# Edgeless rows of a two-layer graph network: x + b2 formed by TensorE in PSUM instead of by VectorE, chunks dealt 6, 18, 38, 18

**Profiler page.** One profiled execution on the slowest core, in us unless ns is written; L12 is line 12 of the kernel. 1 busy time (PEld: TensorE's weight loads), 2 busy tenths in 40 slices (PEclk: granted clock), 3 DMA queues, 4 the chain that ended last, 5 costly groups with the idle time before them and its releaser, 6 DMA issues. The chain is left out here.

```text
span 4016.2 us, 38903 instructions
## 1 busy us (share of the span) xinstructions
PE 1053.4 (26%) x3174; PEld 663.8 (17%) x3174; DVE 3194.9 (80%) x13787; ACT 1848.5 (46%) x7050; POOL 2351.0 (59%) x2372
## 2 busy tenths in 40 slices
PE   0010100003312552333300331153443343132321
PEld 0000000001102441111100110143343111122221
DVE  7875755279979998999978997897887687887875
ACT  0001224027760226777730775176666587155553
POOL 7747747767720007777711774277777675267776
PEclk9999555556655655666655665566666555555555
DMA  2214420055510114444303451022222343334332
GB/s 58 62 38 122 135 79 1 8 175 147 146 45 15 57 57 111 121 121 120 110 16 157 140 147 51 26 97 96 95 92 93 121 153 114 31 70 72 74 75 47
DMA packets 131745, 350.67 MB, mean 87 GB/s; under 512 B 49389, under 2 KB 53102, under 8 KB 129848
## 3 DMA queue, kind: packets, MB, share of 16 engines
q0 software_dynamic: 75264, 127.10, 15.5%
q1 hardware_dynamic: 54816, 214.97, 14.8%
q10 hardware_dynamic: 1560, 7.68, 0.5%
HBM read 183.43 MB, written 169.17 MB: 88 GB/s over the span
## 5 line engine op out<-in xcount | busy, mean ns | idle before, releaser
L1189 POOL DMA_INDIRECT big<-sums,s_dstart_i x392 | 375.0, 957 | 261.3 <-POOLq L1112 136.5
L1029 POOL DMA_INDIRECT big<-hidden,src_start_i x196 | 187.4, 956 | 381.3 <-POOLq L1265 321.9
L985 DVE TENSOR_TENSOR_SCAN big<-psum,big 128x99 f32<-128x99 f32 x1300 | 331.5, 339 | 35.4 <-ACT big L959 35.2
L2116 POOL DMA_INDIRECT v_y<-mixed,dst_start_i x196 | 188.0, 959 | 158.7 <-POOLq L937 92.5
L1790 POOL DMA_INDIRECT g_x<-in_x,s_gather x196 | 192.7, 983 | 133.5 <-POOLq L937 71.3
L1809 POOL DMA_INDIRECT out_rows<-g_result,s_scatter x196 | 219.4, 1119 | 77.4 <-issue 55.4
L1154 POOL DMA_INDIRECT back<-record,edge_of x196 | 189.9, 969 | 122.9 <-issue 55.5
L1809 POOL DMA_INDIRECT out_rows<-v_result,d_scatter x196 | 197.7, 1009 | 76.9 <-issue 57.3
L873 POOL DMA_INDIRECT gd_ring<-in_x,dst_gather x196 | 185.6, 947 | 97.4 <-issue 58.5
L1851 POOL DMA_INDIRECT big<-mixed_m,src_start_i x196 | 186.8, 953 | 76.2 <-issue 59.4
L592 POOL DMA_INDIRECT big<-in_x,src_gather x196 | 191.3, 976 | 67.8 <-issue 61.2
(11 more groups left out here) (496 smaller groups left out, 6353.8 us busy)
## 6 DMA issues: line engine op xcount, KB each, us to landing
sums<-big SPq DMA_DIRECT2D x14, 1848.0 KB
zn_x<-in_x SPq DMA_DIRECT2D x38, 625.0 KB
out_rows<-zn_result SPq DMA_DIRECT2D x38, 625.0 KB
zc_x<-in_x SPq DMA_DIRECT2D x36, 625.0 KB
out_rows<-zc_result SPq DMA_DIRECT2D x36, 625.0 KB
hidden<-h_hid SPq DMA_DIRECT2D x28, 462.0 KB, 2.5
x_dst<-gd_ring SPq DMA_DIRECT2D x28, 448.0 KB, 2.6
mixed<-g_y SPq DMA_DIRECT2D x28, 448.0 KB, 2.5
```

The source lines that it names most:

```text
L985: nc.vector.tensor_tensor_scan(column, goes_on, column, 0.0, ALU.mult, ALU.add).then_inc(summed, 1)
L1029: gp.indirect_dma_start(out=big[:, t, :], out_offset=None, in_=B["hidden"], in_offset=bass.IndirectOffsetOnAxis(ap=B["src_start_i"][:, t:t ...
L1189: gp.indirect_dma_start(out=big[:, t, :], out_offset=None, in_=B["sums"][layer], in_offset=bass.IndirectOffsetOnAxis(ap=B["s_dstart_i"][:, ...
L2116: gp.indirect_dma_start(out=ys[c % 2][:, g, :], out_offset=None, in_=B["mixed"], in_offset=bass.IndirectOffsetOnAxis(ap=B["dst_start_i"][: ...
```

**Timings so far.**

- median of 3 runs: 4019.71 us (4018.46 to 4022.64)
- the profiled execution: its time, its span: 4017.89 us, 4016.2 us
- VectorE busy: 3194.9 us (80%)
- ScalarE busy: 1848.5 us (46%)
- GpSimd busy: 2351.0 us (59%)
- TensorE busy, mean granted clock: 1053.4 us (26%), 0.609
- squares on ScalarE written to PSUM, 125x128: 353 ns each
- squares on ScalarE written to SBUF, 128x128 (`v_junk`): 388 ns each

**Computes.**

```python
def _L0_gnn_ref(x, edge_index, W1, att1, b1, W2, att2, b2, prelu_a):
    ...
    out1 = prelu(hconv(x, W1, att1, b1, row, col), prelu_a)
    out1 = hconv(out1, W2, att2, b2, row, col) + x
    return prelu(out1, prelu_a)
...
x = _layernorm(x + _L0_gnn_ref(x, edge_index, ...), axis=-1)
x = _layernorm(x + _L1_gnn_ref(x, edge_index, edge_attr_3, ...), axis=-1)   # layernorm(layernorm(H + agg) * gamma + beta)
```

**Patch.** TensorE now forms x + b2. Each x tile has a 126th partition that holds b2 ten times, and one matrix `add_b2` (the identity, plus a last row of ones) takes all 126 partitions, so three matmuls per chunk leave x + b2 in PSUM banks 3 to 5. ScalarE clips from there, in three activations, into `below`. VectorE forms x + (x + b2) in three pieces with the second operand in PSUM, and its addition of x and b2 is gone. ScalarE's squares, whose output nobody reads and which lay in banks 3 to 5, go to SBUF. Stage n0 has 18 chunks and c1 has 38.

```diff
-BARE_CHUNKS = {"g": 6, "n0": 20, "c1": 36, "n1": 18}
+BARE_CHUNKS = {"g": 6, "n0": 18, "c1": 38, "n1": 18}
...
+        self.x_b2 = [sb(f"x{k}", [DP + 1, DG, D]) for k in range(2)]
+        self.x = [x[0:DP, :, :] for x in self.x_b2]
+        self.add_b2, self.b2_in, self.sum_up = sb("add_b2", [DP + 1, DP]), sem("b2_in"), sem("sum_up")
...
+        self.unused = [B["edge_w_space"][0:DP, g * D:g * D + D] for g in range(G)]
+        self.unused += [B[n][0:DP, 0:D] for n in ("ex", "coef", "absent")]
+        self.sum_banks = [(first, min(4, DG - first), B["ps"][3 + first // 4][0:DP, :]) for first in range(0, DG, 4)]
...
     def vector(self, dve):
...
             if new:
-                v.scalar_tensor_tensor(out=self.v[other][:, :, :], in0=self.x[other][:, :, :], scalar=2.0, in1=wide(b2, DG),
-                                       op0=ALU.mult, op1=ALU.add).then_inc(self.x_free, 1)
+                dve.wait_ge(self.clipped, c)
+                for first, n, bank in self.sum_banks:
+                    ins = v.tensor_tensor(self.v[other][:, first:first + n, :], self.x[other][:, first:first + n, :],
+                                          bank[:, 0:n * D].rearrange("p (g d) -> p g d", d=D), ALU.add)
+                ins.then_inc(self.x_free, 1)
             if new:
-                dve.wait_ge(self.clipped, c)
                 dve.wait_ge(self.x_free, c)
...
-            if ahead:
-                dve.wait_ge(self.x_in[slot], pair * 16 + 16)
-                v.tensor_tensor(self.below[:, :, :], self.x[slot][:, :, :], wide(b2, DG), ALU.add).then_inc(self.below_up, 1)
...
     def scalar(self, act):
...
             if ahead:
-                act.wait_ge(self.below_up, c + 1)
-                a.activation(self.below[:, :, :], self.below[:, :, :], ACT.Relu, scale=-1.0).then_inc(self.clipped, 1)
+                act.wait_ge(self.sum_up, c + 1)
+                wait(act, self.mean_up, c)
+                for first, n, bank in self.sum_banks:
+                    ins = a.activation(self.below[:, first:first + n, :].rearrange("p g d -> p (g d)"), bank[:, 0:n * D],
+                                       ACT.Relu, scale=-1.0)
+                ins.then_inc(self.clipped, 1)
...
+    def load_b2(self, eng):
+        b2 = self.B["b2"].rearrange("(a g n) -> a g n", a=1, g=1).to_broadcast([1, DG, D])
+        for x in self.x_b2:
+            eng.dma_start(x[DP:DP + 1, :, :], b2).then_inc(self.b2_in, 16)
...
     def tensor(self, pe):
...
+        pe.wait_ge(self.b2_in, 32)
+
         def body(c, pair, slot, live):
+            if live[0]:
+                pe.wait_ge(self.x_in[slot], pair * 16 + 16)
+                wait(pe, self.x_free, c)
+                for first, n, bank in self.sum_banks:
+                    ins = t.matmul(bank[:, 0:n * D], self.add_b2[:, :],
+                                   self.x_b2[slot][:, first:first + n, :].rearrange("p g d -> p (g d)"), start=True, stop=True)
+                ins.then_inc(self.sum_up, 1)
```

More of the change, by code:

```diff
@@ L184, in program @@
         w1s, w2s, m1s, m2s = (sb(n, [P, D]) for n in ("w1s", "w2s", "m1s", "m2s"))
-        edge_w = sb("edge_w", [4 * G, G * D])
+        edge_w_space = sb("edge_w", [P, G * D])
+        edge_w = edge_w_space[0:4 * G, :]
         rows_ = {n: sb("row_" + n, [P, D]) for n in ("b1", "b2", "mb2", "gamma", "beta", "wi1", "wj1", "wi2", "wj2")}
@@ L1399, in sb @@
             return ctx.enter_context(nc.sbuf_tensor(f"z{name}_" + n, shape, F32))
-        self.own, self.act_own, self.x_free, self.below_up, self.clipped, self.mean_up, self.var_up = (
-            sem(n) for n in ("own", "act_own", "x_free", "below_up", "clipped", "mean_up", "var_up"))
+        self.own, self.act_own, self.x_free, self.clipped, self.mean_up, self.var_up = (
+            sem(n) for n in ("own", "act_own", "x_free", "clipped", "mean_up", "var_up"))
         self.roots_up, self.roots_turned, self.roots_row, self.factor_up, self.u_up, self.u_var_up, self.done, self.spread_up = (
@@ L1404, in __init__ @@
         self.x_in, self.stored = ([sem(f"{n}{k}") for k in range(2)] for n in ("x_in", "stored"))
-        self.x, self.v, self.result = ([sb(f"{n}{k}", [DP, DG, D]) for k in range(2)] for n in ("x", "v", "result"))
+        self.v, self.result = ([sb(f"{n}{k}", [DP, DG, D]) for k in range(2)] for n in ("v", "result"))
+        self.x_b2 = [sb(f"x{k}", [DP + 1, DG, D]) for k in range(2)]
+        self.x = [x[0:DP, :, :] for x in self.x_b2]
+        self.add_b2, self.b2_in, self.sum_up = sb("add_b2", [DP + 1, DP]), sem("b2_in"), sem("sum_up")
         self.below = sb("below", [DP, DG, D])
-        self.factor, self.unused = ([B["ps"][first + g // 4][0:DP, (g % 4) * D:(g % 4) * D + D] for g in range(DG)]
-                                    for first in (0, 3))
+        self.factor = [B["ps"][g // 4][0:DP, (g % 4) * D:(g % 4) * D + D] for g in range(DG)]
+        self.unused = [B["edge_w_space"][0:DP, g * D:g * D + D] for g in range(G)]
+        self.unused += [B[n][0:DP, 0:D] for n in ("ex", "coef", "absent")]
+        self.sum_banks = [(first, min(4, DG - first), B["ps"][3 + first // 4][0:DP, :]) for first in range(0, DG, 4)]
         self.mean = [sb(f"mean{k}", [DP, DG]) for k in range(2)]
@@ L1418, in vector @@
         fin = Finished(dve, self.own)
-        b2, beta = B["ps"][7][0:DP, 0:D], B["ps"][7][0:DP, D:2 * D]
-        v.tensor_copy(b2, B["rows_"]["b2"][0:DP, :])
+        beta = B["ps"][7][0:DP, D:2 * D]
+        v.tensor_scalar(self.add_b2[:, :], B["ident"][0:DP + 1, 0:DP], B["ident"][0:DP + 1, DP:DP + 1], None, ALU.add)
         v.tensor_copy(beta, B["rows_"]["beta"][0:DP, :])
@@ L1516, in scalar @@
         if self.beside is not None:
+            self.load_b2(act)
             self.load(act, 0, 0)
@@ L1565, in load_and_store @@
             store(c, slot)
+        self.load_b2(sp)
         load(0, 0)
```

**Effect.** New time over old: 0.9837, so faster.

The changed kernel takes 3955.89 us (median of 4 runs, 3952.34 to 3956.55) against 4020.8 us before (median of 4, 4018.46 to 4022.64). The ratio is 0.9837, 95% interval 0.9820 to 0.9854: faster by 1.6%, 65 us. The profiled execution has a span of 3950.6 us against 4016.2.

What follows compares the result with a forecast made beforehand. VectorE was taken to bound the bare rows, its period falling from 13.73 to 12.5 us. Savings of 45 us in n0, 15 in c1, 18 in n1 and 3 in g, together 81, gave 3939 us, range 3922 to 3968.

Steps and rivals of the forecast that it cites:

- VectorE sets the period: Bare rows, steady state: VectorE is the bound; dropping its b2 addition (1.41 us a chunk) shortens the period from 13.73 to 12.5 us.
- TensorE no bound: Bare rows: a second matmul batch like the one of 4.63 us makes 9.3 us in a 12.5 us period, not limiting.
- The strongest way to a slower kernel: Bare rows: chain from freed x over TensorE, clip and VectorE sets a 15 us period; some 4090 us; slower, chance 0.04.
- The start of a stage: Stage starts in n0, c1, n1: the first chunk waits for TensorE's added batch rather than VectorE, 4 us more each.
- the number of periods: Chunks credited with the 1.23 us shorter period: 18 in n0 (22 us), 36 in c1 (44), 18 in n1 (22).
- 45 + 15 + 18 = 78: Forecast savings in us for n0, c1 and n1, from shorter periods and moved chunks, less 4 us per start.
- The end of a stage: End of n0: gathers end about 1118 us and stop the gain; next stage begins near 1122 us instead of 1170.
- Stage g: Stage g: VectorE waits mostly for gathered rows, so only 3 us are saved.

**Why the prediction was right, and 17 us too low.**

**The main cause.** The kernel became 65 us faster, 4020.8 to 3955.89 us, because one VectorE addition of 125 x 1280 per chunk went away in three stages whose end VectorE's work on the bare rows had set. VectorE's steady period, the time from one chunk to the next, fell from 13.68 to 12.32 us. With an addition of the same size put back on VectorE, its result unused, and everything else left as changed, the kernel took 4048.7 us, 98 us more by the ratios, and the period was 13.73 us. The rest of the change costs some 32 us, as that kernel is this much slower than the old one with the same dealing (4016.28 us). With the old dealing of chunks the changed kernel took 3971.19 us, 0.9887 of the time before by the ratios; with the new dealing alone the old kernel took 1.0002 of it. So the shorter period, less what the rest of the change costs, gives about 45 us, and the new dealing adds 20 more, which come only from the two together: two chunks leave n0, where they would have shown, and go to c1, where otherwise the bare rows would have waited some 20 us for GpSimd at the stage's end.

**VectorE sets the period: right.** The forecast took 1.41 us off VectorE, put 0.1 to 0.2 us back for three pieces instead of one operation, and came to a period of 12.5 us, 1.23 less. Measured were 1.61 us for the pieces against 1.48, and 12.32, 1.35 less; its 13.73 for the period before was one of the longer kind. It had also charged ScalarE's squares, written to SBUF instead of PSUM, with holding up VectorE's reciprocal by 0.1 us. They did become slower (386 ns each for 353), but in the steady period they end before VectorE asks. The Trainium skill, ScalarE: Activation LUTs, "Step-by-step: what each stage is for", says that ScalarE reaches PSUM faster than SBUF; the trace agrees, by those two numbers.

**TensorE no bound: right, with room to spare.** The forecast had 9.3 us of matmuls in a period; 4.11 + 2.31 us ran. The strongest way to a slower kernel, in which the chain from the freed x over TensorE to the clip makes a period of 15 us, did not come about: the clip ended 1.7 us before VectorE's next period in n0. The terms of that rival, 9.3 us of matmuls, 1.7 of clip and 4.9 of squares, add up to 15.9 us and not 15. No row gives the 4.9; ten squares at 388 ns are 3.9, which would make it 15. By 15 us the 74 chunks come to 94 us more, not the 130 stated.

**The start of a stage and the number of periods: the terms that were mis-sized.** The forecast lost 4 us at each of the three starts, because the first chunk waits for TensorE's batch. It was 6.3 us in n0, 7.0 in c1 and 6.0 in n1. The rows of n0 before the change:

```profile
865.00 11.67 SPq L1530 DMA_DIRECT2D zn_x<-in_x  x3
873.50 1.49 DVE L1454 TENSOR_TENSOR zn_below<-zn_x,psum 125x1280 f32<-125x1280 f32 x1
874.90 1.48 DVE L1438 SCALAR_TENSOR_TENSOR zn_v<-zn_x,psum 125x1280 f32<-125x1280 f32 x1
```

and after it (one row merges three loads of x in either kernel; the first goes out at the time shown):

```profile
865.21 1.62 SPq L1543 DMA_DIRECT2D zn_x<-in_L_gnn_b  x2
866.88 16.42 SPq L1546 DMA_DIRECT2D zn_x<-in_x  x3
875.29 4.60 PE L1564 MATMUL psum<-zn_x,zn_add_b 126*125 126x512 f32 x6 [155.71 <-DMA zn_x<-in_x]
879.93 1.36 ACT L1511 ACTIVATE zn_below<-psum 125x512 f32<-125x512 f32 x3 [208.60 <-PE psum L1564]
881.40 1.62 DVE L1447 TENSOR_TENSOR zn_v<-zn_x,psum 125x512 f32<-125x512 f32 x3 [7.72 <-ACT zn_below L1511]
```

From the first use of x to the first operation on v it is 6.11 us (875.29 to 881.40) instead of 1.40: the batch took 4.60 and the clip another 1.36, so this alone is 4.7 us against the forecast's 4. Another 1.6 us pass before x is used at all (10.0 us after the stage's first work instead of 8.5). The new kernel issues two small loads of b2 ahead of the first load of x, which goes out 1.6 us after the stage's first work instead of with it; the forecast had no term for these loads. That they cause the 1.6 us fits the rows, and no run took them out.

The forecast also counted the shorter period for every chunk. In n1 the three periods that follow the first operation on v take 35.06 us against 35.11, so they gain nothing; in them VectorE waits for ScalarE (7.7 us for the statistics, 4.7 before). So only 14 of the 18 chunks in n1 gained: 14 x 1.35 = 19 less 6 is 13 us, which is what SyncE's arrival at the barrier moved by (275.2 to 262.2 us from the stage's begin). The forecast had 22 less 4, 18 us. Over the three stages the periods gave some 81 us where 88 were forecast, and the starts cost 19 where 12 were. The bare rows thus came to an end 40, 11 and 13 us sooner, 64 us in all, where the forecast had 45 + 15 + 18 = 78. These 14 us are most of the miss.

**The end of a stage: a floor that the forecast had too low.** The forecast let the next stage begin about 4 us after the last gather. In the three stages of the changed kernel it begins 12.4 us (1118.14 to 1130.58), 18.5 us and 12.6 us after the last gather's record ends. In n0 and n1 that is the landing of 2 us, a drain of GpSimd of 6.9 us, and 3.6 to 3.9 us to open the barrier and clear semaphores. Before the change the bare rows stood 41.1, 13.4 and 14.7 us behind the end of that drain. Those 69 us, give or take the few by which the gathers' end moves, were all that could be had in these stages, so the forecast's 78 were out of reach even if its sums on the bare rows had been right. In the changed kernel itself the floor took only about 1 us, since the bare rows had come no further than to it. The Trainium skill, Perfetto Trace Analysis, "DMA Instruction — SWDGE (GPSIMD)", says that the recorded end of such a DMA is that of the descriptors' writing and not of the data's landing. The traces agree: the wait on the last gather passed 1.7 us after its record in one run and 3.6 us in another.

Two runs show the floor. With six chunks left out the kernel took 3945.2 us (ratio 0.9826), 4 us below the changed kernel by the ratios instead of 74. With the first chunk of each stage formed on VectorE, so that its work on v began 4.6 us earlier in n0, the kernel took 3954.5 us (ratio 0.9849), no less than the changed kernel. So the start and the floor bind at nearly the same place, and mending the start alone gives nothing.

**Stage g: 3 us forecast, none came.** The stage took 291.2 us for 290.3. VectorE waits there for gathered rows, 82.5 us before and 89.5 after, so what it saved it seems to have waited.

By stages the misses are n0 5, c1 4, n1 6 and g 4, 19 us in all, against a miss of 17 us in the time. They all go one way, and the range of 3922 to 3968 us was wide enough for them.

**What to carry to other kernels.**

Where two chains run side by side up to a barrier, note for each when it reaches the barrier, including what the busy rows leave out (landings, drains, stores), and take the difference as the most that shortening one of them can give. Work dealt over such stages has to be dealt again when its price changes: here the same dealing was worth nothing before and 20 us after. Count the gain only over the periods in which the shortened engine really sets the pace, not over the filling and emptying of a pipeline.

**What the runs showed of the hardware that was not expected.**

GpSimd's drain at the end of n0 and n1 took 6.9 us after 196 gathers, and 8.1 us at the end of c1 after 392, in every run, although it began only after the last gather had landed. Its length does not simply follow the number of indirect DMAs: after shorter series elsewhere in the changed kernel it was 2.0 us (24 of them), 3.8 us (46) and 1.4 us (126). No run here shows what it does in that time.

TensorE ran the same batch at two speeds. At the start of n0, after 156 us without a matmul, the six matmuls that form x + b2 took 4.60 us at a granted clock of 0.50, the lower level of 1.2 GHz. In the steady state the same six follow right behind 4.1 us of other matmuls and took 2.31 us at a granted clock of 1.00, which is 2.4 GHz. Windows of the changed kernel (us, then busy time and instructions of PE, PEld, DVE, ACT, POOL; clock, DMA):

```profile
875.20:879.90 4.70, 4.60 (x6) 1.83 (x6) 0.00 (x0) 0.00 (x0) 3.48 (x5) 0.50 0.64 161
965.10:968.80 3.70, 3.70 (x5) 1.61 (x6) 3.66 (x16) 2.93 (x15) 2.83 (x3) 0.54 0.50 171
969.00:971.40 2.40, 2.36 (x7) 0.95 (x6) 2.21 (x15) 2.08 (x11) 1.96 (x2) 1.00 0.44 127
```

With more work for TensorE the mean granted clock in n0 was 0.78 instead of 0.62 (960 to 1060 us). It was 0.76 with the VectorE addition put back and the period as long as before, so the shorter period is not the reason. The added batch took half of what the same batch took at the start of n0.
